# Threshold rows ahead of ten stores in the DMA queue, and thresholds handed over one step sooner

## The edit

`TURN` goes from (7, 3) to (6, 2): in each half the transposes, the copy to `thrT` and the five row DMAs stand one step sooner in the order of TensorE, ScalarE and SyncE. In the queue the ten stores stand behind the second half's rows, the store of `attn` and the load of `x_in`; they used to follow the 18 stack copies at once. All else is the same.

```diff
-TURN = (7, 3)
+TURN = (6, 2)
...
                                 sp.dma_start(dst[r0:r0 + DH, bass.ds(r * (H * S), H * S)].rearrange("d (h s) -> d h s", h=H),
                                              parts[:, part, c0:c0 + S]).then_inc(s_stack.sem, 16)
+                rows(i, TURN[1])
+                if on("back", i):
+                    wait(sp, s_attn, i, 1)
+                    sp.dma_start(attn_dram[i - 5], attn[:, :, :].rearrange("p t d -> p (t d)")).then_inc(s_attn_saved.sem, 16)
+                if on("ln", i) and (not static(i) or i > FIRST):
+                    if on("front", i):
+                        wait(sp, s_base, i, 1)
+                    sp.dma_start(x_in[:, :, :], x_v[i + 3]).then_inc(s_x.sem, 16)
+                if on("front", prev(i)):
                     rv = ring(sp, i, 1, RING_V)
                     for p in range(PARTS):
                         for c in range(2):
...
                     for kept, ring_buf in ((base_dram, base_r), (gate_dram, gate_r), (xn_dram, xn_r)):
                         sp.dma_start(kept[i + 1], ring_buf[:, bass.ds(rv, 1), :, :].rearrange("p r t d -> p (r t d)")).then_inc(s_saved.sem, 16)
-                rows(i, 3)
-                if on("back", i):
-                    wait(sp, s_attn, i, 1)
-                    sp.dma_start(attn_dram[i - 5], attn[:, :, :].rearrange("p t d -> p (t d)")).then_inc(s_attn_saved.sem, 16)
-                if on("ln", i) and (not static(i) or i > FIRST):
-                    if on("front", i):
-                        wait(sp, s_base, i, 1)
-                    sp.dma_start(x_in[:, :, :], x_v[i + 3]).then_inc(s_x.sem, 16)
-                rows(i, 7)
+                rows(i, TURN[0])
```

## The program it belongs to

```python
xn = _layernorm(x)
q, k, v = heads(xn @ Wq + bq), heads(xn @ Wk + bk), heads(xn @ Wv + bv)
qn, kn = q / norm(q), k / norm(k)
scores = jnp.einsum('bhqd,bhkd->bhqk', qn, kn) / temp
vals, idx = jax.lax.top_k(scores, 64)            # of 256 keys
w = jax.nn.softmax(vals, axis=-1)                # scattered back, zeros elsewhere
out = einsum('bhqk,bhkd->bhqd', attn, v) ... @ Wo + bo
out = x + gate * out + (1 - gate) * xn + einsum('bsi,oi->bso', xn, sign(weight))
```

## The kernel as it stood

| | before |
|---|---|
| median of 3 runs | 2224.46 us (2223.6 to 2227.41) |
| profiled execution, its own time | 2225.89 us |
| span of the profiled execution | 2223.6 us |
| TensorE matmul busy | 1637.8 us (74%) |
| VectorE busy | 1683.0 us (76%) |
| ScalarE busy | 1523.6 us (69%) |
| GpSimd busy | 1523.4 us (69%) |
| DMA queue 1, share of 16 engines | 24.7% |

### Its profile

How to read it: one execution, slowest core, us unless ns; L and a number is a source line. 1 busy time by engine, 2 the same in 40 slices (tenths; PEclk the granted TensorE clock), 3 DMA queues, 4 the chain that set the end, 5 groups by cost and what they waited for, 6 DMA issues and landing times. The chain is left out here.

```text
span 2223.6 us, 71946 instructions
## 1 busy us (share of the span) xinstructions
PE 1637.8 (74%) x21931; PEld 1280.6 (58%) x21932; DVE 1683.0 (76%) x3821; ACT 1523.6 (69%) x2190; POOL 1523.4 (69%) x4121
## 2 busy tenths in 40 slices
PE   2356788888888888888888888888888787651111
PEld 1235666666666666666666666666667676540010
DVE  5222689888888888888888888888888898873333
ACT  2245688888888888888888888888888786551000
POOL 5465688887878888788787888888888787830000
PEclk9855999989989999999999998999989998755555
DMA  1433332222222222222222333233332300000000
GB/s 33 70 50 48 50 50 48 47 47 47 48 47 48 47 47 48 47 47 48 46 48 46 48 48 48 48 48 48 48 48 48 48 12 8 7 9 24 19 18 22
DMA packets 160423, 92.09 MB, mean 41 GB/s; under 512 B 11744, under 2 KB 160288, under 8 KB 160288
## 3 DMA queue, kind: packets, MB, share of 16 engines
q1 hardware_dynamic: 159200, 90.04, 24.7%
q10 hardware_dynamic: 1088, 0.52, 0.1%
HBM read 8.20 MB, written 40.63 MB: 22 GB/s over the span
## 5 line engine op out<-in xcount | busy, mean ns | idle before, releaser
L616 PE MATMUL slot<-q_stack,k_stack 128*128 (+1 forms) x5120 | 845.0, 302 | 268.0 <-DVE mask_d L1167 123.0
L831 ACT ACTIVATE mask_a<-slot 128x1024 bf16<-128x1024 f32 x768 | 763.3, 1024 | 217.7 <-PE slot L616 209.1
L616 PEld LDWEIGHTS slot<-q_stack,k_stack 128*128 (+1 forms) x5120 | 500.3, 104 | 497.7 <-issue 257.8
L1125 DVE MAX8 top<-p_sel 128x8 f32<-128x256 f32 x1024 | 387.4, 419 | 53.0 <-issue 49.3
L1167 DVE TENSOR_SCALAR mask_d<-slot 128x1024 bf16<-128x1024 f32 x256 | 310.7, 1214 | 152.2 <-PE slot L616 150.5
L647 PE MATMUL p_sel<-k_stack,q_stack 128*128 (+1 forms) x1024 | 276.1, 291 | 19.8 <-DVE top L1125 18.0
L650 PE MATMUL p_sel<-neg_ident,mask_d 128*128 128x128 bf16 x2048 | 279.1, 232 | 0.0
L627 PE MATMUL p_cnt<-half_bf,mask_a 128*128 128x1 bf16 x6144 | 232.6, 164 | 15.2 <-ACT mask_a L831 14.4
L627 PEld LDWEIGHTS p_cnt<-half_bf,mask_a 128*128 128x128 bf16 x6144 | 217.4, 97 | 28.6 <-ACT mask_a L831 16.5
L650 PEld LDWEIGHTS p_sel<-neg_ident,mask_d 128*128 128x128 bf16 x2048 | 211.7, 103 | 20.0
L667 PE MATMUL slot<-v_parts,p_hi 128*128 (+1 forms) x2048 | 160.0, 178 | 33.6 <-DVE p_lo L1184 16.8
(11 more groups left out here) (243 smaller groups left out, 3363.5 us busy)
## 6 DMA issues: line engine op xcount, KB each, us to landing
q_stack<-parts SPq DMA_DIRECT2D x288, 64.0 KB
k_stack<-parts SPq DMA_DIRECT2D x288, 64.0 KB
parts_scratch<-parts SPq DMA_DIRECT2D x192, 64.0 KB
value_scratch<-v_parts SPq DMA_DIRECT2D x32, 200.0 KB
q_stack<-thrT SPq DMA_DIRECT2D x320, 12.0 KB
x_in<-in_L_attn_x SPq DMA_DIRECT2D x32, 128.0 KB, 2.2
base_scratch<-base_r SPq DMA_DIRECT2D x32, 128.0 KB
gate_scratch<-gate_r SPq DMA_DIRECT2D x32, 128.0 KB
```

What stands on the lines that cost most here:

```text
L616: mm = pe.matmul(slot[SLOT[st]][:, hh * 512 + kt * S:hh * 512 + (kt + 1) * S], operand(k_stack, st, h, kt * P, P), operand(q_stack, st, h, ...
L831: act.activation(mask_a[j][:, :, :, :].rearrange("p a t s -> p (a t s)"), slot[SLOT[C[j]]][:, :], ACT.Sign).then_inc(s_mask[j].sem, 1)
L1125: ins = dve.max(top8[gp // 4][:, qt, hp, :], p_sel[:, qt * S:(qt + 1) * S])
```

## On the chip

Run time went up by 4.3%.

The changed kernel takes 2319.57 us (median of 4 runs, 2313.8 to 2329.08) against 2224.03 us before (median of 4): a ratio of 1.0431, 95% interval 1.0387 to 1.0475. It is 95.5 us slower.

A forecast was written before the change was run, and what follows sets the result against it. No engine was taken as full; waits were what counted. Saving 2.6 us against stalls of 2.7 and 0.8 us gave +0.9 us over some 34 periods, less catching up: 2250 us, 8 times in 10 between 2215 and 2285 us.

The forecast's parts named there:

- the stall in step 6: First half: TensorE waits at the earlier transposes because GpSimd's start is delayed; about 1 us, taken as 0.8 us a period.
- The wait for the rows goes: Second half, before the scores of step 4: TensorE's wait for the threshold rows is lifted, saving 2.6 us a period.
- A stall in step 2: Second half: TensorE, and ScalarE behind it, wait at the earlier transposes for GpSimd's thresholds; 3.1 us read, 2.7 us taken.
- The sum: Whole kernel: -2.6 + 2.7 + 0.8 = +0.9 us a period over some 34 periods, about 30 us, less other engines' catching up.
- The stores' new place costs nothing: Ten stores start after the rows, near 1020 us; ScalarE waits for them in step 5, counted as nothing.
- The strongest way to the other side: GpSimd stalls of only 1.5 us in step 2 and none in step 6 leave 1.1 us a period, about 2187 us.

## Looking back

### Why the prediction was wrong

It forecast 2250 us, slower, and 2319.57 us was measured: the direction and the places were right, the size was not, mainly because of one term, the stall in step 6.

**Main cause.** TensorE takes its instructions in order, and one step sooner the transposes of the thresholds come before GpSimd has computed them, in both halves. TensorE stood there for 168.2 us in the profiled execution (64 times), none before. The change gave back 84.3 us of waiting for the threshold rows. The net, 83.9 us, is nearly all of the 87.9 us by which the span grew. With three more GpSimd operations (1.01 us) ahead of each handing over the kernel took 82.4 us more, and with 2.3 us of its work given to VectorE 29.5 us less, so the thresholds do set the pace. By the Trainium skill's page "TensorE: Matmul & The Clock Gate", section "The mechanism", matmuls start and end in program order; the trace agrees, with TensorE idle for 2.98 us in front of the transposes though the next scores were behind them.

**The wait for the rows goes, 2.6 us a period.** Right. It was 64.1 us in 25 waits; after the change the steady stretch has none.

**A stall in step 2 takes its place, 2.7 us.** Nearly right. In the old trace the thresholds were done 3.1 us after the scores that now stand ahead of the transposes, and this was marked down to 2.7 us for milder periods; the steady stretch after the change shows 2.98 to 3.23 us. Taking the reading as it stood would have been better.

**A stall in step 6, 0.8 us. This is the term that failed.** It was found as 17.7 us from the counts to the thresholds, less 16.4 us in which TensorE gets to the transposes, 1.3 us, and cut to 0.8 us on the ground that GpSimd had been finishing other work first. Measured, the stall is 1.86 us, more than twice the forecast. Two readings failed.

First, the cut. GpSimd now starts at 1042.57 us, right behind the copy of the counts that begins at 1042.22 us, so the other work is gone. But that saved only 0.4 us (0.35 us from counts to start, before 0.74 us), and its chain, the operations that depend on one another from the counts to the thresholds, now takes 17.2 us and not 16.9. It is done at 1059.79 us, 17.6 us after the counts.

Second, the 16.4 us. TensorE is ready for the transposes at 1058.06 us (1057.39 + 0.67), 15.8 us after the counts. The 16.4 us came from the old trace with the 2.65 us wait for the rows taken out, but behind that wait TensorE had also run slower. Two lines of sums show it, the kernel before first (stretch, its length, busy us of TensorE, of its weight loads, VectorE, ScalarE, GpSimd, then the granted clock as a share of full speed, DMA share, GB/s):

```profile
1023.89:1027.00 3.11, 3.04 (x17) 2.00 (x18) 2.33 (x5) 1.29 (x2) 3.11 (x6) 0.60 0.29 91
```

```profile
1042.00:1045.11 3.11, 2.63 (x30) 1.80 (x27) 2.33 (x5) 2.73 (x6) 2.54 (x6) 1.00 0.30 84
```

Both stretches begin with the scores of step 4. Before, TensorE had stood for 2.65 us, the granted clock averaged 0.60 in the 3.1 us that follow, and it got through 17 matmuls; after, without the wait, the clock was 1.00 throughout (2.4 GHz) and it got through 30. From these scores to the last ones ahead of the new place took 16.5 us before (1023.89 to 1040.40 us) and 16.1 us after (1042.00 to 1058.06 us). With 0.13 us from the end of the thresholds to the start of the transposes the parts add up: 17.57 - 15.84 + 0.13 = 1.86 us.

**The sum, +0.9 us a period over some 34 periods.** The terms as measured give -2.6 + 3.0 + 1.9 = +2.3 us, and the period grew by 2.5 us (56.7 to 59.2), almost three times the forecast. Of the 1.6 us by which the forecast fell short, 1.1 us is the stall in step 6 and 0.3 us the one in step 2; what the other 0.2 us is wasn't traced. The ramps counted in full as well: the transposes are made in 36 periods, and behind the steady part, from 1799 to 2000 us, with several stages idle, TensorE waited 3.8 to 4.9 us for seven of eight of them. Nothing was made up elsewhere, as the prediction had allowed for: 95.5 us over 36 periods is 2.7 us each.

**The stores' new place costs nothing.** True for this kernel, with little room: the last store is issued 4.3 us before ScalarE writes its source again, and no wait shows there. But it holds only together with the earlier transposes. With the new order alone the kernel took 2273.55 us against 2222.34 us: the stores then went out behind rows that were themselves issued in step 3, ScalarE waited 3.63 us for the last one in step 5 and TensorE 4.16 us behind it. With the second half's transposes early too, but not the first half's, it took 2259.41 us. With the first half's early, but not the second half's, ScalarE waited for the stores again and the kernel took 2343.51 us, most of that loss in stops of TensorE at the start of a pass (below). With both halves' transposes early and the stores in their old place it took 2333.61 us, so the loss doesn't need the stores' new place.

**The strongest way to the other side,** stalls of 1.5 us and none, did not come about. Even with 2.3 us of GpSimd's work moved to VectorE the stalls in step 2 and step 6 were 1.03 and 1.86 us, and the kernel took 2290.07 us.

### What to carry to other kernels

Before a handing over is moved forward, read when its producer is done, not only when its consumer is late. Where the producer works in a chain that starts from the consumer's own result (counts, thresholds, scores with them), a stall at one place delays the start of the next chain: add up the chain's own length and the consumer's time from the same event. Mark the difference down only by what a row shows, and when a wait is taken out of a reading, look whether the engine ran at a lower clock behind it, for that goes too. A transfer that is put further back in a queue needs a look at who waits for the end of it. Where ScalarE had to wait for the last store, it wrote 1.8 us after that store's issue (1014.66 to 1016.49 us); by that the 4.3 us between issue and write in the changed kernel left about 2.5 us of room (an estimate), and with the rows in their old place the room was -3.6 us. And a change of timing alone can bring in a cost that no sum has, as the stops below show, so a kernel that differs by one edit is not always slower by that edit's own term.

### What the runs showed of the hardware that was not expected

**Stops at the start of a pass.** In six of the runs TensorE stopped for 4.6 to 5.8 us at the start of some passes of the loop, with no semaphore that it waited for ("issue"). No such stop stands in the passes of the kernel before and of the changed one. The pages differ in one more thing, the queue of kind "instruction" named q8 (packets, MB, share): first the changed kernel, then the one with both the new order and only the second half early, then the one with only the first half early.

```profile
q8 instruction: 52, 0.85, 0.2%
```

```profile
q8 instruction: 151, 2.47, 0.5%
```

```profile
q8 instruction: 205, 3.36, 0.7%
```

The kernel before has 52 packets too. The second has 99 more and 11 such stops, the third 153 more and 17: nine further packets (about 0.15 MB) for each stop, (2.47 - 0.85) / 11. With the new order alone there are 108 more packets and 12 stops, and with the earlier transposes alone 72 more and 8. With three more GpSimd operations there are 108 more and 12 stops, with v split by VectorE 72 more and 8. The times of the packets fit: in the changed kernel none starts between 354 and 1722 us, while with only the second half early the nine of one pass start at 1052.5, 1053.1 and 1057.7 us and then one about every 8 us until 1104.2 us, and the stop in that pass lasts from 1052.4 to 1057.35 us. So the stops go with instructions being read again during the pass. That they are TensorE's own is likely, but the queue doesn't name the engine. Why they are read in some passes and not in others wasn't found; it depends on timing, since the instructions are the same in a disturbed pass and in the next one.

What a stop costs depends on what it hides. Where TensorE would have stood for the thresholds in step 2 anyway, it takes the place of that wait: 60.7 against 59.2 us a period with the earlier transposes alone. Where it would not, it costs its whole length and more: 63.1 against 57.5 us with only the first half early. With only the second half early such passes come about every second time from 1057 us on, and two periods together take 116.5 us (1014.63 to 1131.11 us) against 113.7 us for two undisturbed ones (900.91 to 1014.63 us). The stops may also be why the runs with the new order alone spread so much (2248.44 to 2319.35 us, against 2219.81 to 2227.35 us before). That isn't shown, since the number of stops is known for the profiled executions only, and the four runs with only the second half early, 11 stops in the profiled one, lie within 5 us.

**GpSimd stands while VectorE makes `p_lo`.** In the changed kernel the GpSimd operation at 1058.10 us takes 1.28 us, where the same one of the other half takes 0.32 us (at 1030.45 us), and it ends 0.2 us behind the VectorE operation that writes `p_lo` (1057.98 + 1.22). This is the rule and not chance: of 176 such VectorE operations from 400 to 1700 us, 132 have beside them one GpSimd operation that takes over 0.6 us more than its median, and each of these ends 0.1 to 0.5 us after the VectorE operation. In 22 more cases two GpSimd operations share the delay, and in the last 22 GpSimd was idle or nearly so. Three such places lie in the chain between the counts at 1042.22 us and the thresholds at 1059.79 us and make up about 2.5 of its 17.2 us (an estimate, by the medians). No run moved these operations apart, so what the chain would take without them is open.
